# Splitting the aggregation's 128x128x128 products into four 32-column tiles

## The edit

For each graph and each c, the one matmul with 128 stationary columns is replaced by R = 4 matmuls with DK = 32 stationary columns each. They write four partition ranges of the same bank, and each has the same attenT as its moving operand. The order of the products and the semaphores are unchanged.

```diff
                 for g in range(G):
-                    last = mm(bank[:, g * N:(g + 1) * N], fp[u.parity][:, g, c * P:(c + 1) * P], attenT[:, g, :],
-                              start=True, stop=True)
+                    for r in range(R):
+                        f0 = c * P + r * DK
+                        last = mm(bank[r * DK:(r + 1) * DK, g * N:(g + 1) * N], fp[u.parity][:, g, f0:f0 + DK],
+                                  attenT[:, g, :], start=True, stop=True)
                 has_filled(last, f"AG{c}")
```

## The computation

```python
feat_proj = jnp.einsum('bnh,oh->bno', feats, fc_w) + fc_b
q = jnp.einsum('bnh,oh->bno', feat_proj, q_w) + q_b
k = jnp.einsum('bnh,oh->bno', feat_proj, k_w) + k_b
masked = q + jnp.swapaxes(k, 2, 1) + (1.0 - adj_mat) * NEG_INF
masked = jnp.where(masked >= 0, masked, LEAKY_SLOPE * masked)
atten = softmax(masked, axis=-1)
x = jnp.einsum('bnm,bmh->bnh', atten, feat_proj) + feats   # the aggregation
# second layer, H = 8 heads of DK = 32 features
logits = jnp.einsum('bhqd,bhkd->bhqk', q, k) / np.sqrt(DK)
attn = softmax(logits + jnp.log(jnp.clip(adj, ADJ_MIN, None))[:, None])
out = jnp.einsum('bhqk,bhkd->bhqd', attn, v)
y = layer_norm(x + out.reshape(b, n, d) @ Wo.T + bo)
```

## Baseline

| what | value |
|---|---|
| time, median of 3 | 928.95 us (928.0 to 931.8) |
| the profiled execution's own time | 931.97 us |
| its span | 930.2 us |
| PE busy | 903.0 us (97%), 12726 instructions |
| PEld busy | 810.5 us (87%) |
| POOL busy | 716.9 us (77%) |
| DVE busy | 677.0 us (73%) |
| ACT busy | 604.5 us (65%) |
| mean granted clock of PE | 0.989 |

### One profiled run, no edit

One profiled execution on the slowest core, in us unless ns is written; L12 is line 12 of the kernel. 1 busy time (PEld: TensorE's weight loads), 2 busy tenths in 40 slices (PEclk: granted clock), 3 DMA queues, 4 the chain that ended last, 5 costly groups with the idle time before them and its releaser, 6 DMA issues.

```text
span 930.2 us, 30060 instructions
## 1 busy us (share of the span) xinstructions
PE 903.0 (97%) x12726; PEld 810.5 (87%) x12726; DVE 677.0 (73%) x1395; ACT 604.5 (65%) x1321; POOL 716.9 (77%) x548
## 2 busy tenths in 40 slices
PE   8799999999999999999999999999999999999876
PEld 8688899998889998889999888999998899998765
DVE  4467787777778777778777777877777787777563
ACT  4467767666766766776676677666667767665641
POOL 2278787779878777977877887887788787778762
PEclk9999999999999999999999999999999999999987
DMA  5111212211221221121122112112111212201001
GB/s 170 35 47 58 70 48 69 70 59 42 64 70 47 70 70 55 40 71 62 55 70 60 50 55 69 59 58 70 58 47 58 70 48 69 70 25 35 25 24 35
DMA packets 33397, 54.10 MB, mean 58 GB/s; under 512 B 2928, under 2 KB 20848, under 8 KB 33264
## 3 DMA queue, kind: packets, MB, share of 16 engines
q1 hardware_dynamic: 33264, 52.19, 17.8%
HBM read 35.40 MB, written 16.78 MB: 56 GB/s over the span
## 4 chain that ended last, share of the span: by engine, by line
PE 94%; DVE 3%; ACT 1%; DMA 0%; issue 0%; SPq 0%; DVEq 0%
PE f_ps L297 41%; PE a_ps L459 9%; PE s_ps L385 7%; PE o_ps L432 7%; PE f_ps L348 7%; PE s_ps L404 6%; PE a_ps L435 6%; PE s_ps L398 3%; PE a_ps L452 3%; PE f_ps L339 1%; PE f_ps L332 1%; PE s_ps L391 1%; DVE neg_max L785 1%; PE f_ps L312 1%; DVE OT_lo L810 0%; DMA xT_in<-in_xT 0%
## 5 line engine op out<-in xcount | busy, mean ns | idle before, releaser
L988 POOL TENSOR_TENSOR probs<-probs,adj_clip 128x512 f32<-128x512 f32 x254 | 365.0, 1451 | 61.4 <-ACT probs L612 61.4
L785 DVE TENSOR_REDUCE neg_max<-s_ps 128x4 f32<-128x512 f32 x256 | 163.6, 679 | 21.5 <-PE s_ps L385 21.5
L978 POOL TENSOR_TENSOR x1T_lo<-x1T,x1T_hi 128x512 fp32r<-128x512 f32 x62 | 84.0, 1378 | 108.3 <-ACT x1T_hi L582 108.3
L612 ACT ACTIVATE probs<-s_ps 128x512 f32<-128x512 f32 x256 | 132.1, 603 | 28.3 <-PE s_ps L404 28.3
L778 DVE SCALAR_TENSOR_TENSOR x1T<-f_ps,cols,xT_in 128x512 f32<-128x512 f32 x64 | 48.0, 751 | 114.8 <-PE f_ps L348 114.7
L432 PE MATMUL o_ps<-probs,V 128*32 128x128 f32 x2048 | 105.1, 277 | 0.0
L435 PE MATMUL a_ps<-probs,ones 128*32 128x128 f32 x2048 | 103.5, 274 | 0.0
L1000 POOL TENSOR_TENSOR out_gamma<-scaled,rows 128x512 f32<-128x512 f32 x63 | 81.5, 1293 | 6.4 <-DVE scaled L850 6.4
L626 ACT ACTIVATE log_var<-mean_var,eps_col 128x2 f32<-128x2 f32 x64 | 18.5, 289 | 100.8 <-DVE mean_var L830 100.8
L597 ACT ACTIVATE QT<-f_ps,bq_scaled 128x512 f32<-128x512 f32 x64 | 43.5, 679 | 62.3 <-PE f_ps L297 62.3
L1009 POOL TENSOR_TENSOR out_sb<-out_gamma,rows 128x512 f32<-128x512 f32 x63 | 82.3, 1307 | 0.1
(11 more groups left out here) (131 smaller groups left out, 2661.0 us busy)
## 6 DMA issues: line engine op xcount, KB each, us to landing
xT_in<-in_xT SPq DMA_DIRECT2D x32, 512.0 KB, 3.2
out<-out_sb SPq DMA_DIRECT2D x63, 256.0 KB, 2.2
adj_in<-in_adj SPq DMA_DIRECT2D x32, 256.0 KB, 2.8
adjT_in<-in_adjT SPq DMA_DIRECT2D x32, 256.0 KB, 2.6
w_in<-in_wT SPq DMA_DIRECT2D x1, 1024.0 KB, 8.9
fcw_nat<-in_fc_w SPq DMA_DIRECT2D x1, 256.0 KB, 2.9
fcw_in<-in_fc_wT SPq DMA_DIRECT2D x1, 256.0 KB, 5.0
rows<-in_row_vectors SPq DMA_DIRECT2D x1, 256.0 KB, 9.4
```

Source lines behind the costliest of these rows:

```text
L612: fn(probs[p][:, r, :, :, :], s_ps[r][:, :], ACT.Exp).then_inc(exp_ready, 1)
L785: v.tensor_reduce(neg_max[:, r, :], s_ps[r][:, :].rearrange("p (j n) -> p j n", j=S * C), AX_X, ALU.max, negate=True).then_inc(max_ready, 1)
L978: g_.tensor_tensor(x1T_parts[k.parity][1][:, c, :, :], x1T[k.parity][:, c, :, :], x1T_parts[k.parity][0][:, c, :, :].bitcast(F32), ALU.sub ...
L988: g_.tensor_tensor(probs[p][:, r, :, :, :], probs[p][:, r, :, :, :], adj_clip[:, S * p:S * (p + 1), :].unsqueeze(2).to_broadcast([P, S, C, ...
```

## Measured

About level: a run takes 0.24% more time than it did.

Over 20 runs of each kernel, the kernel with tiles took 932.56 us (930.02 to 933.87) and the kernel before 929.61 us (928.0 to 932.01). The ratio over all runs is 1.0024, with a 95% interval of 1.0016 to 1.0033: slower by about 2.2 us, a real but small change. It is close to the quotient of the means (932.32 and 930.14 us). The medians lie 2.95 us apart because the times of either kernel fall into two bunches (before: 11 runs at 928.0 to 929.7 us and 9 at 931.5 to 932.0; after: 5 runs at 930.0 to 931.1 and 15 at 932.2 to 933.9), and from bunch to bunch the new kernel is slower by 1.8 us (lower) and 1.2 us (upper). The profiled execution of the new kernel has a span of 930.9 us at a granted clock of 0.991 (before: 930.2 us at 0.989).

The account below looks back on a forecast made before the run. The prediction took TensorE to set the time, with 94% of the chain on it. Its terms, -0.2 + 0.2 + 0.05 = +0.05 us per group, x 32 = +1.6 us on 928.95, gave 930.5 us, range 924.5 to 938.

Parts of the forecast that it names:

- TensorE's order sets the time, and each change counts in full, 32 times: Whole kernel: the chain that ended last lies 94% on TensorE, so time added to or taken from its order counts fully.
- four tiled matmuls cost what one full matmul costs, 0.22 us: Inside both aggregations: four products cost 0.88 us tiled, as in full form, so no gain inside the stage.
- a rival on the slow side: Both aggregations: four tiles from one moving operand don't overlap like attend's; 6 us or more added; slower by over 0.5%: 0.28.
- the first aggregation saves about 0.2 us, by going from tiles to tiles: First aggregation, after attend's tiled matmuls: its entry becomes tiled to tiled, saving about 0.2 us per group.
- The step on to the row tiles of the scores: From the first aggregation to the scores: this step was to keep its 0.1 us.
- the second aggregation pays 0.2 us for the exit and 0 to 0.1 us for the entry (0.25 us as booked): Second aggregation, between full-array work: new exit from tiled to full, 0.2 us, and new entry, 0 to 0.1 us, per group.
- VectorE, ScalarE and the transfers keep their work: Outside TensorE: the work of VectorE, ScalarE and the transfers was to stay the same.
- The rival on the fast side: After the second aggregation: exit hides behind the transpose, leaving 6.4 us saved, 922.5 us; faster by over 0.5%: 0.2.
- The sum: Both aggregations: -0.2 + 0.2 + 0.05 = +0.05 us per group, x 32 = +1.6 us.

## Afterwards

### Why the prediction was right, and by which terms

The main cause of the measured +0.24%: TensorE, on which 94% of the chain lies, pays about 0.1 to 0.2 us each time the tile shape changes between two matmuls. Tiling the first aggregation makes it the same shape as the attend stage ahead of it, and with that alone the kernel took 923.85 us against 931.56 us (ratio 0.9928). Tiling the second puts a foreign shape between two full-array stages, and with that alone it took 938.79 us (ratio 1.0091). (These ratios are over all runs, four and seven, and not of the two medians.) The two nearly cancel, and the small excess of the second is the result. The tiling as such costs next to nothing.

- **That TensorE's order sets the time, and each change counts in full, 32 times.** Right. With the first aggregation alone tiled, 29 groups in a row took 7.1 us less in the trace (0.245 us each, 0.215 of it counted at the aggregation), with the second alone 7.6 us more (0.264 us each, 0.265 counted). In time, the ratio of the first of these kernels is worth 0.0072 x 931.56 = 6.7 us.
- **That four tiled matmuls cost what one full matmul costs, 0.22 us.** Right: a set of four tiled matmuls (eight records) takes 2 x (6 + 7 + 7 + 89) = 218 ns from start to start once the stage runs, against two records of 112 ns, 224 ns, in full form. Nothing was lost by four tiles being fed from one moving operand, which was a rival on the slow side.
- **That the first aggregation saves about 0.2 us, by going from tiles to tiles.** Right: 0.215 us, 0.114 at the entry and 0.101 in the stage, whose first full product no longer waits. The step on to the row tiles of the scores costs 203 ns after as well as 205 before, so it kept its price.
- **That the second aggregation pays 0.2 us for the exit and 0 to 0.1 us for the entry (0.25 us as booked).** The sum came out, its parts did not: two misses of opposite sign cancel, which is luck. The entry measured 0.090 us, plus some 0.025 us at the next records inside the stage, at and beyond the top of the estimate, and the sum had used 0.05. The exit, about 0.09 us at the transpose (203 ns instead of 112) and 0.054 us behind it, was less than the 0.2 us booked. In all, 0.090 us at the entry, 0.121 us in the stage up to the transpose and 0.054 us behind it make 0.265 us.
- **That VectorE, ScalarE and the transfers keep their work.** The instructions stayed (1395 on VectorE), but VectorE was busy for 691.8 us instead of 677.0. It held TensorE up no more than before: in a typical group no stage outside the two aggregations and the steps into and out of them grew by more than 1 ns.
- **The rival on the fast side, that the exit hides behind the small transpose (922.5 us).** It did so in part: behind the transpose 55 ns are paid where a full product pays 101 ns (213 against 112 ns, in the kernel that alternates shapes within the stage). The rest is paid, so the kernel with only the second aggregation tiled is 0.9% slower. The 922.5 us of this rival lay outside the stated range of 924.5 to 938 us, though it was called the strongest way to that side.
- **The sum.** Forecast +0.05 us per group and +1.6 us in all; the trace shows +0.050 us per group at the two aggregations and +0.039 us over 29 groups in a row, since stages between them gained some 0.01 us; the runs show about +2.2 us (1.5 to 3.1 by the interval). For 32 groups the 0.039 us are 1.3 us (an estimate from the 29). The 0.9 us beyond it show in no stage of the two traces, whose spans are 0.7 us apart; they lie in how the twenty times of each kernel are spread, and whether the change has a part in that stays open. The time of 932.56 us lies 2 us above the forecast of 930.5, 0.7 us of which come from the reference: three runs of the kernel before gave 928.95 us, twenty gave 929.61.

The rival explanation, a price by the number of matmuls, was excluded three times. The same 768 added matmul instructions gave -0.7% in one stage and +0.9% in the other; two tiles of 64 columns cost the same as four of 32 (1.0095 and 1.0091); and a second stage with half the tiled matmuls but four changes of shape instead of two took 953.16 us, ratio 1.0233.

The trace shows what a change of shape does. Where the shape stays, the weights of the next matmul load 0.11 us ahead of it, under the running one (before, the first load of the second aggregation starts at 422.26, its matmul at 422.38). Where the shape changes, load and matmul start together (after, 422.68 both), and the matmul starts 200 to 211 ns after the one before it, instead of 89 ns between sets of tiles or 112 to 120 ns between full matmuls. The Trainium skill, page "TensorEngine Tiling (Array Packing)", section "Key Properties", states that "Mode switching requires drain", that is, that changing the tiling mode drains TensorE. These traces agree in that every change costs time, about 90 ns at the step itself for an entry or an exit of the second aggregation. Whether the engine truly empties, or only the early load is held back, the records don't separate.

### What to carry to other kernels

Order the work of TensorE by tile shape, and count the changes of shape on its chain: here each was worth about 0.1 us, up to 0.2 us when a full float32 product follows. The kernel before has about ten of them per group of 27.3 us (289 in 790 us), so at 0.1 us each, an estimate, some 1 us per group hangs on the order. A product that needs no tiles could be written in them here at next to no cost (218 ns against 224), which paid next to a stage that was tiled already (-0.7%) and lost between full-array stages (+0.9%). A change that acts in two places should be priced in each and tried in each alone: the half that gains, 0.7%, was hidden by the half that loses.

### What the runs showed that was not expected

- The price of leaving tiles has two parts and depends on what follows: 202 to 204 instead of 112 ns at the first full matmul, then 213 instead of 112 ns behind a full float32 product, but only 83 instead of 28 ns behind the transpose.
- The records of 32-column tiles come in fours that start 6 to 7 ns apart, with 89 ns to the next four. The Trainium skill, page "TensorE: Matmul & The Clock Gate", section "Measured speedup vs the span model", gives about 4 ns of issue per tile; the measured 6 to 7 ns decide here.
- VectorE operations that were not touched took longer when TensorE's stages moved: adj_clip 1218 ns instead of 980 on average (1214 with the second aggregation tiled alone, 1237 with it in 64 columns, 980 with the first alone), OT_lo 1005 ns instead of 903 (980 with the first stage alone). For adj_clip the traces show what goes with it. In 30 of the 32 groups it starts while GpSimd computes x1T_lo, and in every one of the six traces it ends 0.28 us after that operation does; the last adj_clip, with no x1T_lo beside it, takes 419 ns before and 415 ns after. Before, it starts 0.52 us into x1T_lo and takes 1.05 us; after, it starts 0.26 us into it and takes 1.31 us. Its added length is the sooner start against GpSimd, and its end keeps its place. No kernel was made to try this, and OT_lo was not followed up. The x2 in these rows stands for two GpSimd operations, the first of which takes 1.29 us:

```profile
399.33 2.72 POOL L978 TENSOR_TENSOR x1T_lo<-x1T,x1T_hi 128x512 fp32r<-128x512 f32 x2 [3.15 <-ACT x1T_hi L582]
399.85 1.05 DVE L743 TENSOR_SCALAR adj_clip<-adjT_in 128x512 f32<-128x512 f32 x1
...
399.76 2.72 POOL L980 TENSOR_TENSOR x1T_lo<-x1T,x1T_hi 128x512 fp32r<-128x512 f32 x2 [3.12 <-ACT x1T_hi L584]
400.02 1.31 DVE L745 TENSOR_SCALAR adj_clip<-adjT_in 128x512 f32<-128x512 f32 x1
```

- The spans of two profiled executions can differ by more than the kernels do. With only the first aggregation tiled the profiled span was 920.0 us, 10.2 us less than before, while 29 groups in a row explain 7.1 us. The rest lies ahead of them: between 33.5 and 36.5 us the granted clock was 0.50 (1.2 GHz) before, after TensorE had been busy for 1.04 of the 3.00 us from 30 to 33 us, and 1.00 (2.4 GHz) in the other kernel. The first of the 30 compared aggregations starts at 60.5 us before and at 57.5 us in the other, though that much of the difference can't be put down to the clock alone from these traces.
